# Last layer of a graph network: TensorE copies the gathered rows into PSUM, and VectorE's product with the harmonics reads them from there

### What does this kernel compute?

```python
def _L3_gnn_ref(node_features, edge_vectors, edge_index, W, b):
    sources, targets = (edge_index[0], edge_index[1])
    Y = real_sh_l3(edge_vectors)                                # 16 harmonics per edge
    msg = node_features[sources][:, :, None] * Y[:, None, :]    # 32 x 16 per edge
    agg = jax.ops.segment_sum(msg, targets, num_segments=n_atoms)
    out = agg.reshape(n_atoms, -1) @ W + b
    return out
...
x = _layernorm(x + _L3_gnn_ref(x, edge_attr_3, edge_index, L3_gnn_W, L3_gnn_b), axis=-1)
```

### What was edited?

TensorE gets one more stage per group in the last layer: it waits for the gathered rows and multiplies them by the identity into a PSUM bank, after the projection of the group before in the same step. VectorE's product waits for that copy and takes its first operand from the bank; its second, the harmonics, stays in SBUF. The row slot is freed by the copy in place of the product.

```diff
@@ GpSimd
-            steps(pool, [(fetch("l3", [(states, get_3, 0)], ["l3_spread"]), 0),
+            steps(pool, [(fetch("l3", [(states, get_3, 0)], ["l3_rowed"]), 0),
                          (put("l3", put_o, lambda s, c: wide[:, s, c, 0:F]), 8)], unroll=2 * UNROLL)
@@ TensorE
+            def rows3(g, s, k):
+
+                tick(rows_in.sem(s), rows_in.after("l3", s, k + 1))
+                tick(S("l3_spread"), g - 1)
+                pe.matmul(psum[3 + s % 2][:, 0:GC * F].rearrange("p (c f) -> p c f", c=GC), ident[:, :], row[:, s, :, 0:F],
+                          start=True, stop=True).then_inc(S("l3_rowed"), 1)
...
-            steps(pe, [(turn_sums("l3"), 5), (turn_msg("l3", "l3_unfanned"), 3), (project3, 1)])
+            steps(pe, [(turn_sums("l3"), 5), (turn_msg("l3", "l3_unfanned"), 3), (project3, 1), (rows3, 0)])
@@ VectorE, spread3
-                dve.wait_ge(rows_in.sem(s), rows_in.after("l3", s, k + 1))
+                dve.wait_ge(S("l3_rowed"), g + 1)
                 need(dve, S("l3_fanned"), g)
                 yield chain(v.tensor_tensor(spread.rearrange("p (c q f) -> p c q f", c=GC, q=16),
-                                            row[:, s, :, 0:F].unsqueeze(2).to_broadcast([P, GC, 16, F]),
+                                            psum[3 + s % 2][:, 0:GC * F].rearrange("p (c f) -> p c f", c=GC).unsqueeze(2).to_broadcast([P, GC, 16, F]),
                                             kept_g[:, bass.ds(g * GC, GC), AT_HAR:AT_HAR + 16].unsqueeze(3).to_broadcast([P, GC, 16, F]), ALU.mult))
```

### What did one profiled run look like?

The page is one execution under the profiler, slowest core; times in us unless marked ns, Lnnn a source line. Parts: engine busy times, 40 slices in busy tenths (PEclk is TensorE's granted clock), DMA queues, the critical chain, the costliest instruction groups (busy, mean ns, idle before and its releaser), DMA issues.

```text
span 3021.0 us, 34963 instructions
## 1 busy us (share of the span) xinstructions
PE 1682.7 (56%) x7207; PEld 1305.8 (43%) x7207; DVE 2137.4 (71%) x4286; ACT 520.6 (17%) x1857; POOL 2093.0 (69%) x2109
## 2 busy tenths in 40 slices
PE   0001101144427887888888885554598576666663
PEld 0000000144414555666666663443355375566663
DVE  6499988998886887999999995555643364545442
ACT  0001100233312221122222211000343201111111
POOL 7777777477765774776666634776577777777776
PEclk9999995555555665555555555555665587777776
DMA  8812221477732443111111111222122200000000
GB/s 61 76 38 64 43 57 24 113 159 154 148 74 54 94 91 73 23 27 26 26 26 26 25 22 30 38 39 37 27 46 46 47 15 14 15 15 15 16 16 10
DMA packets 408368, 147.24 MB, mean 49 GB/s; under 512 B 326006, under 2 KB 382217, under 8 KB 408296
## 3 DMA queue, kind: packets, MB, share of 16 engines
q1 hardware_dynamic: 301024, 63.98, 11.0%
q0 software_dynamic: 62720, 39.11, 8.8%
q10 hardware_dynamic: 44552, 43.40, 6.9%
HBM read 67.42 MB, written 66.20 MB: 44 GB/s over the span
## 4 chain that ended last, share of the span: by engine, by line
DVE 36%; issue 27%; POOL 22%; DMA 4%; PE 4%; ACT 2%; another core or an unknown queue 2%; DVEq 1%; POOLq 1%; ACTq 0%; SPq 0%
POOL row L609 14%; POOL out L623 7%; DVE late L1810 5%; DVE early L1447 4%; DVE msg L1820 3%; DVE early L1448 3%; DMA row<-states,win 2%; DVE early L1873 2%; DVE late L1793 2%; DVE early L1711 1%; DVE msg L1817 1%; PE bank L795 1%; DMA row<-edge_x,win 1%; DVE late L1800 1%
## 5 line engine op out<-in xcount | busy, mean ns | idle before, releaser
L609 POOL DMA_INDIRECT row<-states,win x784 | 780.2, 995 | 318.8 <-issue 218.1
L641 POOL DMA_INDIRECT row<-in_x,win x392 | 392.5, 1001 | 126.1 <-issue 114.3
L937 PE MATMUL bank<-late,zs 128*128 128x128 f32 x1568 | 278.3, 360 | 214.6 <-DVE msg L1883 188.3
L937 PEld LDWEIGHTS bank<-late,zs 128*128 128x128 f32 x1568 | 270.5, 273 | 226.2 <-issue 226.2
L1711 DVE TENSOR_TENSOR_SCAN early<-flag,early,bank 32x512 f32<-32x512 f32 x192 | 241.2, 1256 | 150.7 <-DMA flag<-cont_d 66.8
L623 POOL DMA_INDIRECT out<-early,win_p x196 | 260.6, 1330 | 73.9 <-issue 57.7
L1873 DVE TENSOR_TENSOR early<-row,kept_g 128x2048 f32<-128x2048 f32 x49 | 112.6, 2298 | 270.2 <-DMA row<-states,win 270.2
L727 PE MATMUL bank<-ident,early 128*128 128x128 f32 x116 | 38.5, 445 | 433.4 <-DVEq L1461 375.4
L609 POOL DMA_INDIRECT row<-edge_x,win x196 | 208.6, 1064 | 91.1 <-issue 51.5
L623 POOL DMA_INDIRECT out<-row,win_p x196 | 205.1, 1047 | 89.8 <-issue 57.2
L609 POOL DMA_INDIRECT row<-res_g,win x196 | 209.1, 1067 | 66.3 <-issue 54.0
(11 more groups left out here) (370 smaller groups left out, 3719.5 us busy)
## 6 DMA issues: line engine op xcount, KB each, us to landing
flag<-cont_d SPq DMA_DIRECT2D x196, 64.0 KB
states<-early SPq DMA_DIRECT2D x49, 256.0 KB, 2.5
row<-states,win POOLq DMA_INDIRECT x784
kept_g<-in_x ACTq DMA_DIRECT2D x39, 320.0 KB, 3.8
states<-kept_g ACTq DMA_DIRECT2D x39, 320.0 KB
out<-kept_g ACTq DMA_DIRECT2D x39, 320.0 KB
kept<-row SPq DMA_DIRECT2D x147, 64.0 KB
row<-in_x,win POOLq DMA_INDIRECT x392
```

The source lines that it names most:

```text
L609: pool.indirect_dma_start(dest, None, tab, bass.IndirectOffsetOnAxis(win[:, turn, j, slot, c:c + 1], 0))\
L641: pool.indirect_dma_start(row[:, s, c, j * F:(j + 1) * F], None, x, bass.IndirectOffsetOnAxis(win[:, turn, j, s, c:c + 1], 0))\
L937: last = pe.matmul(psum[1 + s % 2][:, 0:P].rearrange("p (c e) -> p c e", c=GC), w3_d[:, q, :], v3[:, q, :, :], start=(q == 0), stop=(q == 15))
```

### What were the times without the change?

| what | value |
|---|---|
| median of three runs | 3018.91 us (3013.86 to 3024.08) |
| the profiled execution's own time | 3022.82 us |
| its span | 3021.0 us |
| busy share: TensorE matmul / VectorE / ScalarE / GpSimd | 56% / 71% / 17% / 69% |
| product of the last layer (L1873), 49 times | first at 2409.4 us, last at 2961.2 us |
| its idle time before, ended by the gather's DMA | 270.2 us |
| stores of the last layer (L623, out<-early), 196 | 0.977 / 0.984 / 3.109 us min/median/max, mean 1.330; first at 2467.8 us, last at 3013.5 us |
| fetches (L609, row<-states), 784 in three layers | 0.938 / 0.944 / 3.068 us min/median/max |
| granted TensorE clock, 2430 to 2500 us, and 2700 to 2800 us | 0.82 and 0.77 of full |
| matmul of a 128x128 block against the identity in that layer (L819), two records | 0.39 us |

### What was predicted before the run?

GpSimd's eight indirect DMAs a group were taken to bound the last layer's steady part; 56 us won in 40 steps less 18 us lost in the first eight gave 2981 us, stated as 2984 for the clock, range 2964 to 3005.

### Faster or slower?

The edit saved 0.77% of the run time.

The changed kernel takes 2996.42 us (median of five runs, 2995.34 to 3006.40) against 3021.36 us of the kernel before (median of five, 3013.86 to 3027.99): ratio 0.9923, with a 95% interval of 0.9908 to 0.9939. It is faster by 0.8%. The forecast was 2984 us in a range of 2964 to 3005. The profile of the changed kernel is of the longest of its five executions, 3006.40 us; in it the last layer starts 3.8 us later than in the profile of the kernel before (first fetch at 2407.08 against 2403.26 us), ahead of all that the change touches. So the two profiles differ by 16 us in their spans, and the medians by 25 us.

The account below looks back on a forecast made before the run.

Parts of the forecast that it names:

- the first eight steps: Last layer before the first store: the new loop is slower, about 9.6 against 7.3 us a step, 18 us lost.
- the ring: Last layer: product, transpose, projection and copy run one after another, 9.3 to 10.9 us a step.
- the steady part: Last layer's 40 steps with stores: GpSimd sets the pace at 12.3 us a step, eight indirect DMAs a group.
- its stretch: Last layer: a store starting under VectorE's product takes 3.02 us, not 0.98; expected to go with an operand from PSUM.
- The steady step: Last layer's 40 later steps: 10.9 us each in place of 12.3, 56 us won.
- GpSimd's 10.6 us: Last layer, steady part: GpSimd's own need per step, 4 x 1.25 + 4 x 1.28 us and 0.4 us for windows.
- some jitter: Last layer, steady part: allowance that takes the step from GpSimd's 10.6 us to 10.9 us.
- a projection of 3.81 us: Last layer, TensorE: lower end of the projection time put into the loop's sum, with 5.35 us the upper.
- The sum of 38 us gained: Whole kernel: 56 us won in 40 steps, 18 us lost in the first eight, tail unchanged; gives 2981 us.
- a margin for the clock: Whole kernel: 2981 us raised to 2984 us for the later ones' clock.
- The strongest way to a slower kernel: Last layer: low TensorE clock throughout, projection 6.3 us, loop 12 us, up to 3060 us; chance of slower overall 0.05.

### Why the direction was right and the gain smaller than forecast

**The main cause.** The kernel became 25 us faster since moving one operand of VectorE's product from SBUF to PSUM freed GpSimd's indirect DMAs, worth 74 us of the last layer, and since the copy that brings the operand there took 53 of them back. VectorE's product of the last layer, with both operands in SBUF, held up GpSimd, which set the pace there with eight indirect DMAs per group of edges (four fetch rows, four store results). A store issued under the product took 3.02 us (at 2703.84 us of the kernel before) where others take 0.98 us. With the row operand in PSUM it takes 0.98 us there too, and the mean over the layer's 196 stores fell from 1330 to 993 ns. That the place of the operand does this, and nothing else in the change, was shown by the missing combinations. With the copy kept and the operand back in SBUF the kernel took 3043.1 us, slower than the 3025.3 us of the kernel before, timed beside it; the stores took 1308 ns on average. With the operand in PSUM and no copy (the layer's rows left out) it took 2946.0 us. And with the row slot freed by the product again it took 2999.7 us, where the change took 2996.4 us.

**Where a part of the gain went.** TensorE makes the copy behind the projection (16 accumulated matmuls that need the transposed product) of the group before, so product, transpose, projection and copy follow one another. The four combinations, by the product starts in their traces (the first eight steps have nothing to store yet):

| operand | copy in the chain | first 8 steps, us | other 40, us | kernel, us |
|---|---|---|---|---|
| SBUF | no (before) | 55.1 | 496.7 | 3025.3 |
| SBUF | yes | 85.4 | 488.4 | 3043.1 |
| PSUM | no | 45.0 | 432.7 | 2946.0 |
| PSUM | yes (the change) | 85.8 | 444.6 | 2996.4 (3021.4 before it) |

The operand alone is worth 10 + 64 = 74 us of the layer; the copy behind the projection takes back 41 + 12 = 53 of them, and 21 stay (the profile of the change is of an execution 10 us above its median, so the 25 us between the medians need not all show in it). With TensorE's copy put ahead of the projection the kernel took 2961.2 us, and its first eight steps 45.2 us: there it was the copy's place in the chain that cost, and not the copy. The other 40 took 447.4 us with the copy ahead of the projection, against 444.6 us behind it: for them the other place brought nothing. Counted in the other order, with the copy in place first, the operand is worth 43 us, all of them in the 40 steps; in the first eight (85.4 and 85.8 us) the ring was longer than GpSimd's fetches, stretched or not.

**Point by point.**

- That GpSimd sets the pace in the steady part of the kernel before, and that its stretch goes with the operand from PSUM: right. The Trainium skill, page SBUF — State Buffer, section "SBUF: two separate sides", calls the port pair of VectorE and GpSimd an exclusive lock, taken by a VectorE op "in a 2-port perf mode, or with two SBUF inputs (only against a GpSimd op that reads SBUF)". The traces fit that rule, if an indirect DMA counts as an op that reads SBUF, which no run here shows by itself: 3.02 us under the product with two SBUF inputs, 0.98 us under the one with a PSUM input, and no stretch under the transpose, which has one input.
- The steady step, forecast at 10.9 us for 12.3, 56 us in all, from GpSimd's 10.6 us and some jitter: the size nearly right, the limit not. Measured 11.1 for 12.4, 52 us. GpSimd alone needs 10.8 us (the kernel without the copy), but in the changed kernel it is the ring that sets the step here too. Between 2490 and 2940 us TensorE's copy waited for gathered rows three times, 2.1 us in all, and in 35 of the 40 steps it followed the projection directly. One such step (us in total, times, longest, of the waits; then the timeline):

```profile
PE bank L935 <- DMA row<-states,win: 2.1, 3, 1.0
```

```profile
2756.14 2.29 DVE L1880 TENSOR_TENSOR early<-bank,kept_g 128x2048 f32<-128x2048 f32 x1 [4.40 <-PE bank L935]
...
2761.08 6.76 PE L944 MATMUL bank<-late,zs 128*128 128x128 f32 x32 [3.10 <-DVE msg L1890]
...
2767.68 0.39 PE L935 MATMUL bank<-row,ident 128*128 128x128 f32 x2
...
2768.22 2.29 DVE L1880 TENSOR_TENSOR early<-bank,kept_g 128x2048 f32<-128x2048 f32 x1 [5.83 <-PE bank L935]
```

  This step takes 12.1 us, since its projection takes 6.76 us; with one of 5.44 us a step takes 10.76 us. Ten of the 40 projections took 6.2 to 6.8 us, and their steps 11.6 to 12.2 us. Together these ten are 12 us longer than ten of 5.44 us, about what the 40 steps take more than in the kernel without the copy (444.6 against 432.7 us).
- The first eight steps, forecast at 9.6 us for 7.3, 18 us lost: the term that was mis-sized. They went from 6.9 to 10.7 us, 31 us lost. The sum took a projection of 3.81 us for them, read at a moment of full clock, or little more (9.3 us is the sum with 3.81). In the ring's rhythm the projections took 5.2 to 6.8 us. With 5.4 us in its place the same sum is 10.9 us, close to what was measured. The ring makes 9 of the 13 us that are missing here, and the step of the kernel before, taken at 7.3 us where its product starts give 6.9, the rest.
- The sum of 38 us gained, given as 2984 us after a margin for the clock: measured 25 us between the medians, at 2996 us, inside the range. From the first product to the last, in the two profiles, 21 us were gained: of the 17 us that are missing, 13 lie in the first eight steps and 4 in the other 40.
- The strongest way to a slower kernel, the low clock throughout and a ring of 12 us: it did not come, though part of its mechanism did. The granted clock was 0.81 in the 40 steps (2500 to 2945 us), not lower than the 0.76 of the kernel before (2464 to 2961 us). Only 12 of the 49 projections reached 6.2 to 6.8 us, the rest stayed between 5.1 and 5.5.

The granted clock behind the projections, from windows laid on single ones, first of the kernel before, then of the changed one (window, length, busy time of each engine with instruction counts, granted clock, DMA share, GB/s):

```profile
2421.30:2425.10 3.80, 3.76 (x34) 3.77 (x35) 1.57 (x2) 0.00 (x0) 3.19 (x3) 1.00 0.09 13
2428.60:2434.00 5.40, 5.40 (x34) 5.38 (x35) 3.42 (x2) 0.00 (x0) 3.98 (x5) 0.69 0.05 9
```

```profile
2429.50:2434.80 5.30, 5.30 (x33) 5.30 (x34) 0.05 (x1) 0.00 (x0) 4.08 (x5) 0.69 0.09 16
2450.50:2457.20 6.70, 6.70 (x34) 6.70 (x35) 0.97 (x1) 0.00 (x0) 0.50 (x1) 0.54 0.06 16
```

At 1.00, the 2.4 GHz level, a projection takes 3.8 us; where part of it or nearly all of it runs at the 1.2 GHz level, 5.4 or 6.7 us. In the kernel before the first of these four followed 1.4 us of idle TensorE, the second 3.0 us; in the changed kernel the two followed 4.82 and 4.54 us, since in a ring TensorE waits out product and transpose each time. The idle time alone does not give the length: 1.39 us also stood before a projection of 5.2 us in the kernel before, and 4.5 us before both one of 5.21 and one of 6.76 us (the latter in the window from 2450.50). But in the changed kernel, with 2.2 us of idle or more before every projection, none took less than 5.1 us.

### What carries over to other kernels?

When GpSimd issues indirect DMAs at the pace of a kernel, look for VectorE operations with two SBUF operands beside issues that take several times their usual time; moving one operand to PSUM was worth 74 us of 552 here. Whoever puts a new producer in front of such an operation should ask which engine makes it and behind what: a copy queued behind the projection that depends on the last product closed a ring and gave back 53 of the 74 us, the same copy ahead of it only 15 (its two parts took 45.2 and 447.4 us, against 45.0 and 432.7 without a copy). Why those 15 remain was not tried. And when a term of a ring is a TensorE duration that appears in two lengths, take the length that goes with the idle time TensorE will have in the new rhythm, not the shortest one.

### What did the runs show of the hardware that was not expected?

- A held-up indirect DMA ends 0.87 us behind the end of the product (product 2703.70 + 2.29 us, store 2703.84 + 3.02 us), almost its whole undisturbed time of 0.98 us: whatever it did before the product's end counts for little. A store that began 0.7 us into a product, in place of 0.14, ended 0.87 us behind it as well (product 2717.03 + 2.29 us, store 2717.74 + 2.45 us). The Trainium skill, page SBUF — State Buffer, section "A bandwidth-pool intuition that's wrong (but worth ruling out)", gives "blocked until DVE-end + ~115 ns" for a DMA issued by GpSimd under a copy; the trace here has 0.87 us for an indirect one, and the measurement decides.
- The fetches were held up as well: in the first steps of the kernel before one of four took up to 3.05 us. Without that the first eight steps run in 5.6 instead of 6.9 us, shown by the kernel with the PSUM operand and no copy.
- A product of 128x2048 elements takes the same time with its broadcast operand in PSUM (2291 ns on average) as with both in SBUF (2298 ns).
